# One Silu over both branches' gates, and a branch-free softplus over both halves, in a fused Mamba and mixture-of-experts layer

**Profile.** One profiled execution on the slowest core, in us unless ns is written; L12 is line 12 of the kernel. 1 busy time (PEld: TensorE's weight loads), 2 busy tenths in 40 slices (PEclk: granted clock), 3 DMA queues, 4 the chain that ended last, 5 costly groups with the idle time before them and its releaser, 6 DMA issues. The chain is left out here.

```text
span 997.1 us, 9653 instructions
## 1 busy us (share of the span) xinstructions
PE 748.7 (75%) x2336; PEld 320.1 (32%) x2336; DVE 785.8 (79%) x1394; ACT 511.0 (51%) x961; POOL 485.7 (49%) x380
## 2 busy tenths in 40 slices
PE   1565786688698969968698859885997689758827
PEld 1221232234233423323333423332433333223312
DVE  0441787789989997979899997999799988998632
ACT  1226543755287536835386537753684358524312
POOL 0002643783359435944368435943496347745400
PEclk9987596769799979989899979998998989767858
DMA  4200600060204102240206011320214020302001
GB/s 133 96 12 0 169 1 11 0 170 0 77 21 138 43 1 96 51 131 0 96 0 179 1 55 41 117 64 1 85 43 137 0 86 19 76 0 86 12 27 68
DMA packets 32964, 58.39 MB, mean 59 GB/s; under 512 B 6064, under 2 KB 15504, under 8 KB 32912
## 3 DMA queue, kind: packets, MB, share of 16 engines
q1 hardware_dynamic: 31760, 56.15, 19.0%
q10 hardware_dynamic: 1152, 1.70, 0.5%
HBM read 38.70 MB, written 2.36 MB: 41 GB/s over the span
## 5 line engine op out<-in xcount | busy, mean ns | idle before, releaser
L1012 POOL TENSOR_TENSOR pS<-hS,Crep 128x512 f32<-128x512 f32 x256 | 333.9, 1309 | 347.4 <-DVE hS L763 346.6
L763 DVE TENSOR_TENSOR_SCAN hS<-pA,bS 128x512 f32<-128x512 f32 x256 | 309.6, 1210 | 21.4 <-ACT pA L563 20.8
L395 PE MATMUL pA<-stk,rep_sel 128*128 128x512 f32 x256 | 163.5, 640 | 120.3 <-DVE hS L763 120.2
L563 ACT ACTIVATE pA<-pA,a_neg 128x512 f32<-128x512 f32 x256 | 165.9, 651 | 88.7 <-PE pA L395 87.5
L755 DVE TENSOR_TENSOR bS<-pU,Brep 128x512 f32<-128x512 f32 x256 | 172.7, 675 | 25.9 <-PE pU L404 22.1
L599 ACT ACTIVATE hid<-tS 128x512 f32<-128x512 f32 x144 | 90.6, 629 | 138.4 <-DVE tS L872 131.3
L376 PE MATMUL pAcc<-hid,w2T 128*128 128x512 f32 x288 | 146.2, 599 | 1.0 <-ACT hid L599 1.0
L395 PEld LDWEIGHTS pA<-stk,rep_sel 128*128 128x128 f32 x256 | 54.3, 212 | 245.6 <-DVE hS L763 208.2
L404 PE MATMUL pU<-stk,rep_sel 128*128 128x512 f32 x256 | 115.1, 450 | 3.6 <-DMA stk<-lo 3.6
L372 PE MATMUL bank_x<-xnT_x,w1T 128*128 128x512 f32 x144 | 82.5, 656 | 7.4 <-DVE tS L872 6.6
L412 PE MATMUL pY<-pS,sum_sel 128*32 128x512 f32 x512 | 80.6, 706 | 3.5 <-POOL pS L1012 3.5
(11 more groups left out here) (149 smaller groups left out, 958.1 us busy)
## 6 DMA issues: line engine op xcount, KB each, us to landing
wbc<-w_dram_x SPq DMA_DIRECT2D x32, 512.0 KB, 5.5
wbc<-w_dram_w SPq DMA_DIRECT2D x32, 512.0 KB, 5.4
stk<-hi SPq DMA_DIRECT2D x64, 128.0 KB, 2.4
stk<-lo SPq DMA_DIRECT2D x64, 128.0 KB, 2.4
x_in<-in_x SPq DMA_DIRECT2D x8, 256.0 KB, 6.5
out<-x SPq DMA_DIRECT2D x8, 256.0 KB, 3.5
hS<-in_rep_sel ACTq DMA_DIRECT2D x2, 256.0 KB, 7.0
w1T<-in_w1T ACTq DMA_DIRECT2D x2, 256.0 KB, 8.4
```

The lines of the kernel that those rows point to most:

```text
L395: pe.matmul(pA[k % 2][:], rep_sel[:, s, :], stk[0][h][:, q, :], start=True, stop=True).then_inc(dtrep_ok, 1)
L563: act.activation(pA[k % 2][:], pA[k % 2][:], ACT.Exp, scale=a_neg[:, k:k + 1]).then_inc(dA_ok, 1)
L763: dve.tensor_tensor_scan(hS[k % 4][:], pA[k % 2][:], bS[k % 4][:], 0.0, ALU.mult, ALU.add).then_inc(h_ok, 1)
L1012: pool.tensor_tensor(pS[k % 8][:], hS[k % 4][:], Crep[p][:], ALU.mult).then_inc(p_ok, 1)
```

**Old kernel.**

| | before |
|---|---|
| median of 3 runs | 1001.68 us (1000.54 to 1002.27) |
| profiled execution | span 997.1 us, first to last instruction; its own time is not listed apart from the three, which lie 3.4 to 5.2 us above that span |
| PE busy | 748.7 us (75%) |
| DVE busy | 785.8 us (79%) |
| ACT busy | 511.0 us (51%) |
| POOL busy | 485.7 us (49%) |
| 325 to 436 us: PE, DVE, ACT, POOL busy | 87.70, 95.89, 62.76, 59.90 us |
| 407 to 436 us: PE, DVE, ACT, POOL busy | 19.47, 21.69, 17.23, 22.53 us |

**Task.**

```python
xz = rmsnorm(layernorm(x)) @ in_proj_w.T
x_branch, z_branch = split(xz, 2)              # 256 channels each
x_conv = silu(causal_conv4(x_branch) + conv_b)
dt_low, B_ssm, C_ssm = split(x_conv @ x_proj_w.T)
dt = softplus(dt_low @ dt_proj_w.T + dt_proj_b)
h = exp(dt * A) * h + (dt * x_conv) * B_ssm    # 16 states a channel, over 512 steps
y = ((h * C_ssm).sum(states) + x_conv * D) * silu(z_branch)
out = rmsnorm(y @ out_proj_w.T + residual) * norm_f_w
```

**Change tried.** The half-argument Tanh and the multiplication on VectorE give way to one Silu of 128x2048 elements, for both halves of x and of z. The z products move from slots 27 and 28 to 19 and 20. Softplus(v) was max(v, 0) plus the minimum of Ln(1 + e) with a penalty and a polynomial of e, where e = exp(-|v|), for each half. It becomes max(v, 0) + e * (K + L * ln - (S * ln^2 + C)^2) with ln = Ln(1 + e), on both halves at once. The buffers that served two uses (xm, rr) get their own.

```diff
-        Y_TAP = ((16, 16, 17, 17), (18, 19, 19, 19))
-        Y_SIG, Y_U, Y_XP = (17, 19), (19, 20), 21
-        Y_DT, Y_LG, Y_SP, Y_MIN, Y_SPLIT = (21, 23), (22, 24), (23, 24), (24, 27), (25, 28)
-        Y_B, Y_C, Y_Z, Y_ZS, Y_SZ = 25, 26, (27, 28), (28, 30), (29, 31)
+        Y_TAP = ((16, 16, 17, 17), (17, 18, 18, 18))
+        Y_Z, Y_SILU, Y_XP = (19, 20), 20, 21
+        Y_DT, Y_EX, Y_LG, Y_TM, Y_HI = (22, 23), 23, 24, 24, 25
+        Y_DT2, Y_DTU, Y_SPLIT = (24, 24), (25, 27), (26, 28)
+        Y_B, Y_C = 25, 26
...
 # ScalarE
-                            act.activation(th[h][:], xc[h][:], ACT.Tanh).then_inc(thu_ok, 1)
...
-                            act.activation(th[2 + h][:], sz[1 - p][h][:], ACT.Tanh).then_inc(thz_ok, 1)
...
+                    if k == Y_SILU:
+                        act.wait_ge(xz_ok, m * 2 * HV + 2 * HV)
...
+                        act.activation(uz[1 - p][:], xz[:], ACT.Silu).then_inc(silu_ok, 1)
+                        act.preload_act_table_set("natural_log_exp_and_others")
...
-                            act.activation(ab[h][:], ab[h][:], ACT.Exp, scale=-1.0).then_inc(ex1_ok, 1)
-                            act.activation(dt_[h][:], ab[h][:], ACT.Ln, bias=1.0).then_inc(lu_ok, 1)
-                            act.activation(th[h][:], ab[h][:], ACT.Square, bias=l1p[:, 0:1]).then_inc(pu_ok, 1)
-                            act.activation(th[2 + h][:], ab[h][:], ACT.Identity, bias=l1p[:, 2:3], scale=L1P_1).then_inc(pz_ok, 1)
-                            act.activation(th[h][:], th[h][:], ACT.Square, bias=l1p[:, 1:2],
-                                           scale=L1P_4 ** 0.5).then_inc(pv_ok, 1)
...
+                    if k == Y_EX:
+                        act.wait_ge(ab_ok, m * HV + HV)
+                        act.activation(ab[:], ab[:], ACT.Exp, scale=-1.0).then_inc(ex1_ok, 1)
+                    if k == Y_LG:
+                        act.wait_ge(ex1_ok, m + 1)
+                        act.activation(lg[:], ab[:], ACT.Ln, bias=1.0).then_inc(lg_ok, 1)
+                        act.wait_ge(lg_ok, m + 1)
+                        act.activation(dt_[:], lg[:], ACT.Square).then_inc(sq1_ok, 1)
+                        act.wait_ge(sq1_ok, m + 1)
+                        act.activation(dt_[:], dt_[:], ACT.Square, bias=sp_b[:, 0:1], scale=SP_S).then_inc(sq2_ok, 1)
+                    if k == Y_HI:
+                        act.wait_ge(dt_ok, m * HV + HV)
+                        act.activation(hi_dt[:], dt_[:], ACT.Copy).then_inc(hid_dt_ok, 1)
...
             def iteration(n, p, parts):
-                act.preload_act_table_set("natural_log_exp_and_others")
...
 # TensorE
                     if k == Y_XP:
-                        pe.wait_ge(u_ok, m * HV + HV)
+                        pe.wait_ge(xz_ok, m * 2 * HV + 2 * HV)
+                        project((silu_ok, m + 1), [xpT[:, h, :] for h in range(HV)], [u_[1 - p][h] for h in range(HV)])
...
 # VectorE
-                            dve.scalar_tensor_tensor(u_[1 - p][h][:], th[h][:], 1.0, xc[h][:], ALU.add, ALU.mult).then_inc(u_ok, 1)
-                            dve.scalar_tensor_tensor(sz[1 - p][h][:], th[2 + h][:], 1.0, sz[1 - p][h][:], ALU.add, ALU.mult).then_inc(sz_ok, 1)
-                            dve.scalar_tensor_tensor(cr[h][:], ab[h][:], L1P_END, dt_[h][:], ALU.is_lt, ALU.add).then_inc(cr_ok, 1)
-                            dve.tensor_tensor(dt_[h][:], th[h][:], cr[h][:], ALU.min).then_inc(sp_ok, 1)
+                    if k == Y_TM:
+                        dve.wait_ge(sq2_ok, m + 1)
+                        dve.scalar_tensor_tensor(dt_[:], lg[:], SP_L, dt_[:], ALU.mult, ALU.subtract).then_inc(spl_ok, 1)
+                        dve.wait_ge(spl_ok, m + 1)
+                        dve.scalar_tensor_tensor(dt_[:], dt_[:], SP_K, ab[:], ALU.add, ALU.mult).then_inc(sp_ok, 1)
...
 # GpSimd
-                            pool.tensor_tensor(th[h][:], th[h][:], th[2 + h][:], ALU.add).then_inc(pq_ok, 1)
-                            pool.tensor_tensor(th[h][:], th[h][:], ab[h][:], ALU.mult).then_inc(pe_ok, 1)
+                        if k == Y_DT2[h]:
+                            pool.wait_ge(sp_ok, m + 1)
+                            pool.tensor_tensor(dt_[:, h, :], rl[:, h, :], dt_[:, h, :], ALU.add).then_inc(dt_ok, 1)
+                        if k == Y_DTU[h]:
+                            pool.wait_ge(silu_ok, m + 1)
                             pool.wait_ge(dt_ok, m * HV + h + 1)
+                            pool.tensor_tensor(dtu[h][:], u_[1 - p][h], dt_[:, h, :], ALU.mult).then_inc(dtu_ok, 1)
```

More of the change, by code:

```diff
@@ L37 @@
 EPS = 1e-5
-L1P_END, L1P_A, L1P_B = 0.25, -0.47413625748750937, 0.6647123928384187
-L1P_4, L1P_1, L1P_0 = 0.12399149556933389, -0.2907872449753729, 0.9018925940947519
+SP_S, SP_C, SP_K, SP_L = 0.036874836084725714, -1.1298120519975388, 2.276475185078262, -0.49999745917974786
 UX, UG, UW = 20, 3, 15
@@ L79, in build_program @@
         eps_col = sb("eps_col", [P, 1])
-        l1p = sb("l1p", [P, 3])
+        sp_b = sb("sp_b", [P, 1])
         C = ("w", "x")
@@ L119, in build_program @@
         xmT = sb("xmT", [P, L])
[L120 to L124, removed]
+        xz = sb("xz", [P, 2 * HV, L])
+        xm = sb("xm", [P, TT, DM])
+        uz = [sb(f"uz{p}", [P, 2 * HV, L]) for p in range(2)]
+        u_ = [[uz[p][:, h, :] for h in range(HV)] for p in range(2)]
+        sz = [[uz[p][:, HV + h, :] for h in range(HV)] for p in range(2)]
         Brep = [sb(f"Brep{p}", [P, L]) for p in range(2)]
         Crep = [sb(f"Crep{p}", [P, L]) for p in range(2)]
[L127 to L130, removed]
+        ab = sb("ab", [P, HV, L])
+        rl = sb("rl", [P, HV, L])
+        lg = sb("lg", [P, HV, L])
+        dt_ = sb("dt", [P, HV, L])
         dtu = [sb(f"dtu{h}", [P, L]) for h in range(HV)]
-        hi = [[sb(f"hi{h}{i}", [P, L], F32R) for i in range(2)] for h in range(HV)]
+        hi_dt = sb("hi_dt", [P, HV, L], F32R)
+        hi_du = sb("hi_du", [P, HV, L], F32R)
+        hi = [[hi_dt[:, h, :], hi_du[:, h, :]] for h in range(HV)]
         lo = [[sb(f"lo{h}{i}", [P, L], F32R) for i in range(2)] for h in range(HV)]
@@ L139, in build_program @@
         yg = [sb(f"yg{h}", [P, L]) for h in range(HV)]
-        rr = rl[0][:].rearrange("p (a d) -> p a d", a=TT)
+        rr = sb("rr", [P, TT, DM])
         ms = sb("ms", [P, TT])
@@ L182, in build_program @@
         ln_ok = sem("ln"); qy_ok = sem("qy"); lq_ok = sem("lq"); ry_ok = sem("ry"); xm_ok = sem("xm"); rsq_ok = sem("rsq")
[L183 to L188, removed]
+        xmT_ok = sem("xmT"); xz_ok = sem("xz"); silu_ok = sem("silu")
+        dbl_ok = sem("dbl"); B_ok = sem("B"); C_ok = sem("C")
+        ab_ok = sem("ab"); rl_ok = sem("rl"); ex1_ok = sem("ex1"); lg_ok = sem("lg"); sq1_ok = sem("sq1"); sq2_ok = sem("sq2")
+        spl_ok = sem("spl"); sp_ok = sem("sp"); dt_ok = sem("dt"); dtu_ok = sem("dtu")
+        hid_dt_ok = sem("hi_dt"); hid_du_ok = sem("hi_du"); lo_ok = sem("lo"); stk_ok = [sem(f"stk{h}") for h in range(HV)]
         dtrep_ok = sem("dtrep"); durep_ok = sem("durep"); dA_ok = sem("dA"); b_ok = sem("b"); h_ok = sem("h")
@@ L213, in build_program @@
         UG_T, UG_GATE, UG_SWT = 0, 1, 2
-        UX_MM, UX_FIN, UY_T, UY_X, UY_DTL, UY_DT, UY_B, UY_C, UY_Z = 0, 9, 10, 11, 13, 14, 16, 17, 18
+        UX_MM, UX_FIN, UY_T, UY_XZ, UY_DTL, UY_DT, UY_B, UY_C = 0, 9, 10, 11, 15, 16, 18, 19
         X_FIN = 12
@@ L266, in build_program @@
         block = ctx.enter_context(nc.Block())
-        N_FIRST, N_SP, N_ACT, N_MEMSET, N_SETUP = 4, 15, 8, 4, 11
+        N_FIRST, N_SP, N_ACT, N_MEMSET, N_SETUP = 4, 15, 8, 2, 8
         @block.sync
@@ L317, in stack @@
                         part = slice(64 * q, 64 * q + 64)
[L318 removed]
+                        sp.dma_start(stk[i][h][0:64, q, :].bitcast(F32), hi[h][i][part].bitcast(F32)).then_inc(stk_ok[h], 16)
                         sp.dma_start(stk[i][h][64:P, q, :].bitcast(F32), lo[h][i][part, :].bitcast(F32)).then_inc(stk_ok[h], 16)
@@ L423, in side_slot @@
                                 if later(m):
-                                    pe.wait_ge(z_ok, m * HV)
+                                    pe.wait_ge(C_ok, m)
                             expert_up("x", m, e, 1 - p)
@@ L496, in side_slot @@
                                 elif s == 0:
-                                    pe.wait_ge(xc_ok, m * HV + h)
+                                    pe.wait_ge(xz_ok, m * 2 * HV + h)
                                 last = pe.matmul(bank["x"][:, s:L], tapT[:, TAPS - 1 - s, h * P:(h + 1) * P], xmT[:, 0:L - s],
@@ L501, in side_slot @@
                                     last.then_inc(full["x"], 1)
+                    for h in range(HV):
+                        if k == Y_Z[h]:
+                            project((xz_ok, m * 2 * HV + HV + h), [inzT[:, h * P:(h + 1) * P]], [xmT[:]])
                     if k == Y_XP:
-                        pe.wait_ge(u_ok, m * HV + HV)
```

(67 more changed lines are left out.)

20 lines of the change are left out of this document (removed).

**Effect.** The kernel now needs 4.2% more time.

| | before | after |
|---|---|---|
| median of 4 runs | 1001.97 us (1000.54 to 1006.03) | 1043.82 us (1041.90 to 1049.52) |
| ratio to before | | 1.0425, 95% interval 1.0388 to 1.0462 |
| profiled execution | span 997.1 us | 1044.16 us, span 1042.4 us |
| first scan starts at | 111.06 us | 119.60 us |
| iterations 1 to 6, first scan to first scan | 106.8, 109.5, 109.2, 107.2, 106.3, 105.9 | 112.7, 115.4, 114.1, 112.6, 112.5, 112.2 |

What follows compares the result with a forecast made beforehand. VectorE was taken to set the loop's pace, with TensorE second. From 1001.7 us, 24 us gained over seven iterations and 5 us lost before the first scan gave 983 us, range 964 to 1005.

Steps and rivals of the forecast that it cites:

- VectorE and TensorE are close where the change acts: From 385 to 407 us, TensorE was put at 20.67 and VectorE at 19.69 busy of 22 us.
- VectorE is relieved of 6.4 us a layer: In each layer, eight VectorE operations of 9.95 us go and two of double width come, relieving VectorE of 6.4 us.
- 3.5 forecast: Time in us a layer claimed for both new double-width VectorE operations, about 1.3 us each and more beside GpSimd.
- VectorE sets the pace: In the loop, VectorE was taken as busiest: 95.9 of a 111 us stretch holding one iteration, TensorE second at 87.7.
- 5.6 were forecast: ScalarE's saving in us a layer: about 3 us of arithmetic and two of four table loads of 1.28 us.
- The gates' block costs 4.9 us on ScalarE: Table load, wide Silu of about 2.3 us and load back: 4.9 us during which no scan gets its decay.
- About 3 us a layer for the block and for the wait for Ln and two Squares: Loss estimated for z products moved to nearly full TensorE, gates' ScalarE block, and VectorE's serial wait: 3 us a layer.
- 3.4 us gained was forecast: Net gain claimed per iteration after the new waits, in each of seven iterations, 24 us in all.
- About 5 us ahead of the first scan: Before the first scan the bare chain grows, z before gates and both halves before either, against two dropped GpSimd steps: +5 us.
- The strongest way to the other side, a late stack of the first half: Late softplus misses next layer's first replication; with Silu block, iterations lose 7 us, not 3: 1011 us; slower overall 0.17.

**Why the prediction was wrong.**

The prediction was 983 us with 0.78 for faster; the kernel takes 1043.8 us where it took 1002.0. The main cause is that the new softplus is made for both halves in one chain, whose ScalarE part runs in the slot in which VectorE wants it. With the same formula and the same Silu, but the softplus taken half by half and a slot ahead of its use, the kernel takes 1003.6 us: 40 of the 42 us are in that arrangement. Two steps of the prediction failed: it took VectorE's relief of 6.4 us a layer off the time, and it allowed 3 us a layer for the new waits, which cost 9.2.

- **VectorE and TensorE are close where the change acts.** Right, and it held more than the prediction made of it. In iteration 4 TensorE is busy 88.4 us after and 87.8 before. When VectorE stops for 4.3 us in slot 24, TensorE stops for 4.06 us too. VectorE's wait for the mixture's products rose from 22.9 to 53.6 us in all. Of the 29.8 us by which it rose inside the iterations, 8.7 are in slot 19, where the new gates move products, 13.4 in slots 22 to 24, and 7.7 in slots 26 and 27, behind the stop in slot 24. With the softplus half by half these last 7.7 us and the 3.9 us of before in slot 27 are gone.
- **TensorE's clock isn't in the sum.** Behind the stop of 2.55 us that the gates cause, and around the one of 4.06 us in slot 24, TensorE ran at a granted clock of 0.50, where before the change slots 21 to 25 of the iterations 1 to 6 ran at 1.00. What that costs can be read where iterations of one kernel differ. With the whole change and VectorE's softplus step a slot later, slots 22 and 23 took 6.13 us at 1.00 and 7.82 us at 0.88. With the new gates alone they took 8.35 us at 1.00 and 12.55 us at 0.62. In the kernel after they took 7.7 to 7.8 us in each of these iterations. An estimate from the first pair is that the gates' stop costs 1.7 us an iteration this way, some 10 us of the 42; the half-by-half kernel still pays it in four of these six iterations. The share behind slot 24 wasn't separated.
- **VectorE is relieved of 6.4 us a layer.** The size was right, 53.3 us in all or 6.7 a layer; the two new operations took 1.22 us each, 2.45 us for 3.5 forecast. That VectorE sets the pace, and that this relief was then subtracted from the time, was wrong. VectorE works in order and waits for others in many slots. In iteration 4 its busy time fell by 7.1 us and its idle time rose by 12.6. With only the formula new, and half by half, VectorE had 12.8 us less work than before, and the first scan to the last took 824.5 us where they took 825.3. ScalarE lost 4.2 us a layer, 2.6 of loads and 1.6 of arithmetic, where 5.6 were forecast; that was no term of the sum.
- **The gates' block costs 4.9 us on ScalarE.** It took 4.5 us (1.28 + 1.91 + 1.28). Slots 19 to 21 are together 3.9 us longer than before. This effect alone was larger than the whole allowance of 3 us.
- **About 3 us a layer for the block and for the wait for Ln and two Squares.** This step failed. The losses were 3.9 us in slots 19 to 21 and 5.3 us in slot 24, 9.2 us in place of 3. VectorE waits 4.4 us in each slot 24 and then does its 2.45 us of work; both lie on the loop's path, because the next scan stands behind them in VectorE's stream. The chain was foreseen and not timed: Ln, Square and Square of 128x1024 take 3.3 us and start only after that slot's decay and its mixture Square. The gain in slots 26 to 31 was 2.7 us, and 0.8 us in the others. The net is about 6 us lost an iteration, where 3.4 us gained was forecast.
- **About 5 us ahead of the first scan.** The forecast was 5 us later, and it was 8.5 us (111.06 to 119.60); with the softplus half by half it was 2.7 us.
- **The strongest way to the other side, a late stack of the first half** (the transfers that bring the next layer's dt and dt*u to TensorE). The time given, 1011 us, was on the right side by luck and 33 us short, as its mechanism isn't what happened. After the change that stack costs TensorE 1.6 us inside all iterations together. It became real when the softplus was put one slot later: TensorE then waited 34.8 us for it inside the loop (44.7 less the 9.9 us before the first scan), and the kernel took 1051.6 us. The chain had no slack behind it.

The two halves of the change were also measured apart: the new gates alone give 1034.6 us, the new softplus alone 1025.8 us. Each is slower by itself, and they don't add. The gates with the old softplus made slots 22 and 23 2.7 us longer than before, nearly all of it at the lower clock; the old softplus has its first product in slot 21, right behind the late gates, but at full clock that order cost 0.3 us. With the softplus half by half the Silu form is 9.3 us slower than the Tanh form (1003.6 against 994.3 us), and in the profiled executions 6.0 us lie before the first scan (113.79 against 107.77), 1.3 us between the first scan and the last (825.8 against 824.5), and 2.6 us behind it, where the work is the same and the granted clock was 0.72 against 0.77. So the Silu block, which makes its slot 4.5 us longer, costs little in the loop. Most of that time comes back in slots 29 to 31 (6.87 against 10.31 us), where the Tanh form still has work for the gates of z that the Silu form did earlier. Which of that work gives it back wasn't separated.

The Trainium skill, "Perfetto Trace Analysis", section "Optimizing Scalar/DVE Operations", says of these two engines that where they aren't saturated but cause bubbles on others, "breaking up instructions may allow work to be completed sooner". The runs agree: ScalarE was at 46% and the split version, with 72 more instructions in all (9472 against 9400), was 40 us faster.

**What to carry to other kernels.**

In a software pipeline of in-order engines, ask of each new operation in which slot its input is made; an engine that reads what another makes in the same slot waits, with its critical work behind it. Merging two staggered chains into one of double width saves instructions and lengthens the chain, and a chain bounded by a deadline at its end can't be moved to hide that. Busy time taken off an engine that waits in most slots is not time gained: sum the waits by slot before subtracting the work. Where the new wait also stops TensorE, read the granted clock of the slots behind it, and compare iterations of one kernel that ran at either level.

**What the runs showed of the hardware.**

- A table load of ScalarE took 1283 ns each, in all kernels, and two of four a layer were saved by the new gates. The Trainium skill, "ScalarE: Activation LUTs", section "What ACT_TABLE_LOAD costs", gives the same figure for the load itself, and its section on table sets advises to batch activations by set. Here the batching saved 2.6 us of loads a layer, and of the two half-by-half versions the one with twice as many loads was the faster (994.3 against 1003.6 us). That the batch has to wait for all four tiles is a likely reason; it wasn't tested by itself.
- A stop of TensorE of 2.54 us, for the new gates, was followed by a stretch at a granted clock of 0.50 in six of seven iterations of the kernel with the gates alone. The mixture's pair of 128x512 products behind it took 1.91 us there and 1.02 us in the iteration in which the clock stayed at 1.00.
- The kernel after the change, with a copy for the Silu, took 1022.2 us at a mean granted clock of 0.873, 1031.5 at 0.859 and 1037.5 at 0.843. The runs of the change itself lay at 0.849 to 0.860, those of before at 0.866 to 0.877. How much of a difference of a few microseconds is clock isn't separated here.
- A VectorE operation with two operands in SBUF took 0.69 us alone and 1.65 us beside GpSimd (the second step of the half-by-half softplus, in slots 24 and 25 of one iteration). The two of double width took 1.23 and 1.22 us in slot 24 of the kernel after, where GpSimd stood idle until they were done.
